# Two heads side by side in the 128 operand rows of the score matmuls

## The edit

QA and KA hold two heads per slot: the 54 rows of an even head at partitions 0 to 53, those of an odd head at 64 to 117. The local attention takes the even heads in its first two groups of four and the odd heads in the other two. The rows of padding are gone, and their loads with them. In the full attention the order on TensorE is now B tile, half an A tile, B tile, the other half, with the B tiles and the half A tiles of one group taken from opposite halves of the rows. B tiles rotate over three PSUM banks, the exponentials have 16 buffers in place of 8, the sums come two blocks of keys later, the copy of each unit's result moves from VectorE to ScalarE, and the loops over units are written out. The weights of the experts have memory of their own and are loaded at the start. ScalarE reorders the q and k weights once per attention.

```diff
-KR = 96
+KR = ROW_PAD
+
+SLOTS = H // 2
+ROW_BASE = (0, 64)
...
+B_BANKS = (4, 5, 7)
+B_ORDER = (0, 2, 1, 3)
+SETS = 4
+AHEAD, TURN_AT, TURN_LEAD = 8, 13, 3
+SLOT_TURN = TURN_AT * HG + 2
+
+
+def b_slot(b):
+    return b if b < SLOT_TURN else b + 2
+
+
+def a_order(heads_odd, heads_even, halves):
+    odd = [(hh, qt, hf) for hf_ in halves for hh in heads_odd for qt in range(4) for hf in hf_]
+    even = [(hh, qt, hf) for hf_ in halves for hh in heads_even for qt in range(4) for hf in hf_]
+    return [x for pair in zip(odd, even) for x in pair]
+
+
+A_TILES = a_order((1, 3), (0, 2), [(0, 1)])
+FIRST_TILES = a_order((1, 3), (0, 2), [(0,), (1,)])
+
+
+def max_col(tile):
+    hh, qt, hf = tile
+    return hh * 8 + qt * 2 + hf
 
...
-        QA = sb("QA", [P, H, T], BF16)
-        KA = sb("KA", [P, H, WK], BF16)
+        QA = sb("QA", [P, SLOTS, T], BF16)
+        KA = sb("KA", [P, SLOTS, WK], BF16)
...
-        ring = sb("ring", [P, 8 * CHUNK + 64])
-        PR = ring[:, 0:8 * CHUNK].rearrange("p (b n) -> p b n", b=8)
+        ring = sb("ring", [P, HG * SETS * CHUNK])
+        PR = ring[:, :].rearrange("p (b n) -> p b n", b=HG * SETS)
...
-        q_kept = nc.dram_tensor("q_kept", [3, HD, H, T], BF16).ap()
-        k_kept = nc.dram_tensor("k_kept", [3, HD, H, WK], BF16).ap()
+        q_kept = nc.dram_tensor("q_kept", [3, 2, HD, SLOTS, T], BF16).ap()
+        k_kept = nc.dram_tensor("k_kept", [3, 2, HD, SLOTS, WK], BF16).ap()
...
+            for dst, name in ((gate, "gate"), (upw, "up"), (down, "down"), (sgate, "sgate"), (sup, "sup"),
+                              (sdown, "sdown"), (router, "router"), (cbias, "cbias"), (spread, "spread")):
+                weight(dst, a[name], w3_in)
+
+            def load_pair(i, half_, slots, loaded):
+
+                q_cols = slice(half_ * T // 2, (half_ + 1) * T // 2)
+                k_cols = (slice(0, PAD + T // 2), slice(PAD + T // 2, WK))[half_]
+                for par in range(2):
+                    rows = slice(ROW_BASE[par] + HD * i, ROW_BASE[par] + HD * (i + 1))
+                    sp.dma_start(QA[rows, slots, q_cols], q_kept[PAIRS[i][0], par, :, slots, q_cols]).then_inc(loaded, 16)
+                    sp.dma_start(KA[rows, slots, k_cols], k_kept[PAIRS[i][1], par, :, slots, k_cols]).then_inc(loaded, 16)
+
             def operands(n):
 
                 if n == 1:
...
-                if n == 0:
-                    sp.dma_start(QA[ROW_BIAS:ROW_BIAS + 3, :, :], a["ones"][:, :, 0:T]).then_inc(rows_in[n], 16)
-                    sp.dma_start(QA[ROW_MAX:KR, :, :], a["zeros"][:, :, 0:T]).then_inc(rows_in[n], 16)
-                    sp.dma_start(KA[ROW_PAD:KR, :, :], a["zeros"][0:KR - ROW_PAD]).then_inc(rows_in[n], 16)
-                    sp.dma_start(KA[ROW_MAX:ROW_MAX + 3, :, :], a["ones"]).then_inc(rows_in[n], 16)
-                else:
-                    sp.dma_start(QA[ROW_MAX:ROW_MAX + 3, :, :], a["zeros"][0:3, :, 0:T]).then_inc(rows_in[n], 16)
-                sp.dma_start(KA[ROW_BIAS:ROW_BIAS + 3, :, :], a[f"kbias{n}"]).then_inc(rows_in[n], 16)
+                    sp.wait_ge(mrow_in[0], 32 * NB)
+                for par in range(2):
+                    base = ROW_BASE[par]
+                    if n == 0:
+                        sp.dma_start(QA[base + ROW_BIAS:base + ROW_BIAS + 3, :, :], a["ones"][:, 0:SLOTS, 0:T])\
+                          .then_inc(rows_in[n], 16)
+                        sp.dma_start(KA[base + ROW_MAX:base + ROW_MAX + 3, :, :], a["ones"][:, 0:SLOTS]).then_inc(rows_in[n], 16)
+                    sp.dma_start(QA[base + ROW_MAX:base + ROW_MAX + 3, :, :], a["zeros"][:, 0:SLOTS, 0:T]).then_inc(rows_in[n], 16)
+                    sp.dma_start(KA[base + ROW_BIAS:base + ROW_BIAS + 3, :, :], a[f"kbias{n}"].rearrange("i (s a) n -> i a s n", a=2)[:, par]).then_inc(rows_in[n], 16)
...
-                for i in range(3):
-                    sp.dma_start(QA[ROW_MAX + i:ROW_MAX + i + 1, :, t * QB:t * QB + nq],
-                                 mrow[16 * i:16 * i + 16, 0:nq]).then_inc(mrow_in[0], 16)
+                for par in range(2):
+                    row = ROW_BASE[par] + ROW_MAX
+                    sp.dma_start(QA[row:row + 3, :, t * QB:t * QB + nq],
+                                 mrow[24 * par:24 * par + 24, 0:nq]).then_inc(mrow_in[0], 16)
...
+            def head_rows(par):
+                return slice(ROW_BASE[par], ROW_BASE[par] + KR)
+
             def a_scores(t, g):
...
-            def a_tile(u, g, k, hh, qt, half_, q0):
-
-                n = u * 32 + k
-                if not isinstance(n, int) or n >= 2:
+            def a_half(u, k, tile, i):
+
+                n, g = u * 32 + k, u % G
+                hh, qt, half_ = tile
+                if i == 0 and n >= 2:
                     pe.wait_ge(a_read[1], n - 1)
-                h = g * HG + hh
-                for i in range(2):
-                    k0 = PAD + half_ * 1024 + i * CHUNK
-                    mm = pe.matmul(ps[:, 2 * (k % 2) + i, :], QA[0:KR, h, bass.ds(q0 + qt * P, P)],
-                                   KA[0:KR, h, k0:k0 + CHUNK], start=True, stop=True)
-                mm.then_inc(a_made[1], 1)
-
-            def b_tile(u, g, kt, hh, q0, last):
-                n = (u * NT + kt) * HG + hh
-                if last and hh >= 2 and kt == 0:
-
-                    pe.wait_ge(a_read[1], NC * G * 32)
-                elif last and kt >= 1:
-
-                    pe.wait_ge(exp_done[1], n - 3)
-                elif not isinstance(n, int) or n >= 2:
-
-                    pe.wait_ge(exp_done[1], n - 1)
-                h = g * HG + hh
-                bank = LAST_BANKS[hh] if last else 4 + hh % 2
-                pe.matmul(ps[:, bank, :], KA[0:KR, h, PAD + kt * P:PAD + (kt + 1) * P],
-                          QA[0:KR, h, bass.ds(q0, CHUNK)], start=True, stop=True).then_inc(b_made[1], 1)
-
-            def sum_tile(u, g, kt):
+                rows, slot = head_rows(hh % 2), 2 * g + hh // 2
+                q0 = u // G * CHUNK + qt * P
+                k0 = PAD + half_ * 1024 + i * CHUNK
+                mm = pe.matmul(ps[:, 2 * (k % 2) + i, :], QA[rows, slot, q0:q0 + P], KA[rows, slot, k0:k0 + CHUNK],
+                               start=True, stop=True)
+                if i == 1:
+                    mm.then_inc(a_made[1], 1)
+
+            def b_tile(u, kt, j):
+
+                b = kt * HG + j
+                slot_ = b_slot(b)
+                before = slot_ - 3
+                if slot_ - SLOT_TURN in (2, 3, 4):
+
+                    if slot_ - SLOT_TURN == 3 and u < NC * G - 1:
+                        pe.wait_ge(mrow_ready[1], u + 2)
+                    before = (SLOT_TURN - 1, SLOT_TURN - 3, SLOT_TURN - 2)[slot_ - SLOT_TURN - 2]
+                elif slot_ > SLOT_TURN:
+                    before -= 2
+                if u or before >= 0:
+
+                    pe.wait_ge(exp_done[1], u * NT * HG + before + 1)
+                g, hh = u % G, B_ORDER[j]
+                rows, slot = head_rows(hh % 2), 2 * g + hh // 2
+                q0 = u // G * CHUNK
+                pe.matmul(ps[:, B_BANKS[slot_ % 3], :], KA[rows, slot, PAD + kt * P:PAD + (kt + 1) * P],
+                          QA[rows, slot, q0:q0 + CHUNK], start=True, stop=True).then_inc(b_made[1], 1)
+
+            def sum_tile(u, kt):
                 pe.wait_ge(exp_done[1], (u * NT + kt + 1) * HG)
                 if kt == 0:
 
                     pe.wait_ge(o_kept[1], u + 1)
                 for hh in range(HG):
-                    mm = pe.matmul(ps[32 * hh:32 * hh + VC, 6, :], V1[:, kt, g * HG + hh, :],
-                                   PR[:, (kt % 2) * HG + hh, :], start=(kt == 0), stop=(kt == NT - 1),
+                    mm = pe.matmul(ps[32 * hh:32 * hh + VC, 6, :], V1[:, kt, u % G * HG + hh, :],
+                                   PR[:, (kt % SETS) * HG + hh, :], start=(kt == 0), stop=(kt == NT - 1),
                                    skip_group_check=True)
                 mm.then_inc(pv_done[1], 1)
 
             def turn_maxima(u):
+
                 pe.wait_ge(mparts_ready[1], u + 1)
-                if not isinstance(u, int) or u >= 1:
-                    pe.wait_ge(mrow_ready[1], u)
-                pe.transpose(ps[:, 7, :].bitcast(BF16)[:, 0:P], mparts[:, :], identb[:, :]).then_inc(mt_made[1], 1)
-
-            A_ALL = [(hh, qt, hf) for hh in range(HG) for qt in range(4) for hf in range(2)]
-
-            AHEAD, TURN_AT = 8, 13
-
-            def unit(qc, g, blocks, final=False):
-
-                u = qc * G + g
-                q0 = qc * CHUNK
-
-                def a_next(k):
-
-                    s = AHEAD + k
-                    g2 = g + 1 + s // 32
-                    over = g2 >= G
-                    if final and over:
-                        return
-                    a_tile(u + 1 + s // 32, g2 % G, s % 32, *A_ALL[s % 32], q0 + (CHUNK if over else 0))
-
-                for kt in blocks:
+                if u >= 1:
```

(167 more changed lines are left out.)

134 lines of the change are left out of this document (52 added, 82 removed).

## The computation

```python
x = x + L0_attn(layernorm(x))   # layernorm inside again; 16 heads of 8, each query sees keys at distance <= 16
x = x + L0_ffn(layernorm(x))
x = x + L1_attn(layernorm(x))   # 16 heads of 8, all 2048 x 2048 scores per head
x = x + L1_ffn(layernorm(x))    # router, 4 of 16 experts, a shared expert

# L1_attn, per head:
score = einsum('bhnd,bhmd->bhnm', q, k) / SCALE + slope[h] * (m - n)     # SCALE = 8 ** -0.5
attn = softmax(score, axis=-1)
out = einsum('bhnm,bhmd->bhnd', attn, v)      # then the output projection Wp and bp
```

## Where the time went without the edit

| | before |
|---|---|
| time, median of 3 runs | 1310.91 us (1281.18 to 1312.2) |
| span of the profiled execution | 1306.2 us |
| TensorE matmuls busy | 1089.8 us (83%), 6450 matmuls |
| VectorE busy | 837.0 us (64%) |
| ScalarE busy | 693.8 us (53%) |
| mean granted TensorE clock | 0.859 |
| DMA bytes | 31.73 MB |
| DMA of zeros to QA and KA, KB | 2880.0 and 2730.0 |

### Its profile

The page is one execution under the profiler, slowest core; times in us unless marked ns, Lnnn a source line. Parts: engine busy times, 40 slices in busy tenths (PEclk is TensorE's granted clock), DMA queues, the critical chain, the costliest instruction groups (busy, mean ns, idle before and its releaser), DMA issues. The chain is left out here.

```text
span 1306.2 us, 20676 instructions
## 1 busy us (share of the span) xinstructions
PE 1089.8 (83%) x6450; PEld 419.0 (32%) x6450; DVE 837.0 (64%) x1714; ACT 693.8 (53%) x1340; POOL 86.0 (7%) x291
## 2 busy tenths in 40 slices
PE   4202699996565499999899999899999999998888
PEld 1102356665230122222222222222222222224556
DVE  6103345547685288888688888688888888823553
ACT  2200233345500277777577777577777777786421
POOL 5000111112300000000000000000000000000100
PEclk8755555577875599999899999899999999999799
DMA  8454530000373000000000000000000000001001
GB/s 200 113 69 74 60 39 3 3 15 1 95 95 75 27 1 1 2 1 1 2 1 1 1 1 1 2 1 1 1 1 1 1 1 1 1 1 41 1 1 33
DMA packets 22244, 31.73 MB, mean 24 GB/s; under 512 B 4863, under 2 KB 16735, under 8 KB 21775
## 3 DMA queue, kind: packets, MB, share of 16 engines
q1 hardware_dynamic: 22165, 30.60, 12.6%
HBM read 22.83 MB, written 7.36 MB: 23 GB/s over the span
## 5 line engine op out<-in xcount | busy, mean ns | idle before, releaser
L1136 DVE TENSOR_REDUCE rawmax<-ps 128x1 f32<-128x1024 f32 x480 | 565.4, 1220 | 168.8 <-PE ps L576 168.2
L917 ACT ACTIVATE ring<-ps 128x512 f32<-128x512 f32 x1024 | 552.5, 596 | 196.4 <-PE ps L593 181.8
L593 PE MATMUL ps<-QA,KA 96*128 (+1 forms) x1024 | 331.8, 388 | 26.3 <-DMA QA<-mrow 18.0
L576 PE MATMUL ps<-KA,QA 96*128 96x512 bf16 x1024 | 281.2, 396 | 39.3 <-DMA KA<-k_kept 26.9
L602 PE MATMUL ps<-ring,V 128*9 128x512 f32 x2048 | 270.3, 600 | 0.6 <-ACT ring L917 0.6
L593 PEld LDWEIGHTS ps<-QA,KA 96*128 96x128 bf16 x1024 | 80.2, 97 | 372.1 <-ACT ring L917 301.8
L1038 DVE CUSTOM_DVE_ANT_0 ring<-ps,maskA 96x128 f32<-96x128 f32 x352 | 80.0, 282 | 127.8 <-PE ps L471 127.8
L576 PEld LDWEIGHTS ps<-KA,QA 96*128 (+1 forms) x1024 | 98.7, 99 | 175.6 <-issue 38.4
L840 ACT ACTIVATE ring<-ps 128x384 f32<-128x384 f32 x88 | 43.2, 491 | 190.1 <-PE ps L487 190.0
L471 PE MATMUL ps<-KA,QA 96*96 96x128 bf16 (+1 forms) x352 | 56.5, 316 | 78.5 <-DMA KA<-k_kept 76.9
L471 PEld LDWEIGHTS ps<-KA,QA 96*96 96x96 bf16 (+1 forms) x352 | 38.9, 186 | 102.5 <-issue 77.4
(11 more groups left out here) (148 smaller groups left out, 701.4 us busy)
## 6 DMA issues: line engine op xcount, KB each, us to landing
KA<-k_kept SPq DMA_DIRECT2D x15, 260.0 KB
QA<-q_kept SPq DMA_DIRECT2D x15, 256.0 KB
q_kept<-big SPq DMA_DIRECT2D x8, 384.0 KB, 11.4
QA<-in_zeros SPq DMA_DIRECT2D x1, 2880.0 KB
KA<-in_zeros SPq DMA_DIRECT2D x1, 2730.0 KB
k_kept<-big SPq DMA_DIRECT2D x6, 384.0 KB, 8.2
QA<-mrow SPq DMA_DIRECT2D x127, 3.0 KB, 1.8
KA<-k_kept SPq DMA_DIRECT2D x3, 390.0 KB
```

Of the source, the lines that this page charges most:

```text
L576: mm = pe.matmul(ps[:, 2 * (k % 2) + i, :], QA[0:KR, h, bass.ds(q0 + qt * P, P)], KA[0:KR, h, k0:k0 + CHUNK], start=True, stop=True)
L593: pe.matmul(ps[:, bank, :], KA[0:KR, h, PAD + kt * P:PAD + (kt + 1) * P], QA[0:KR, h, bass.ds(q0, CHUNK)], start=True, stop=True).then_inc ...
L917: act.activation(PR[:, b, :], ps[:, bank, :], ACT.Exp, scale=HD ** 0.5)\
L1136: v.tensor_reduce(rawmax[:, par, k:k + 1], ps[:, 2 * (k % 2):2 * (k % 2) + 2, :], AX.XY, ALU.max)\
```

## Expected

TensorE was taken to bound the full attention, most of the time, with VectorE the limit after. Savings of 117 us in 15 units, 18 at the start and 5 from early weights make 140: 1311 - 140 = 1171 us, range 1135 to 1225.

## Timing with the edit

New time over old: 0.9167, so faster.

The changed kernel takes 1184.36 us (median of 6, 1174.49 to 1193.69) against 1309.74 us for the kernel before (median of 6, 1281.18 to 1316.33): it is faster, by a ratio of 0.9167 with a 95% interval of 0.9141 to 0.9194. Its executions fall in two groups, near 1175 and near 1193.5 us; the ratio sets the first against the quicker executions of the kernel before (from 1281 us), while both traces are of longer ones (1191.8 and 1306.2 us).

What follows compares the result with a forecast made beforehand.

Steps and rivals of the forecast that it cites:

- the full attention: Fifteen full-attention units: each goes from 48.3 to 40.5 us, 7.8 less, saving 117 us in all.
- the written-out loops: Full attention, slower case: with the more interleaved order they cost 0.15 us per block of 128 keys.
- the limit now: Full attention: VectorE becomes the limit, its 32 reductions of 1.22 us taking 39.0 us per unit.
- score matmuls in opposite halves of the operand rows: Full attention: neighbours run side by side, scores need about 1.0 us per block, TensorE 2.1 us instead of 3.02.
- The start: Ahead of the local attention: padding zeros, 5.6 MB, hold the queue for 30 us; removing them counted as 18 us.
- The local attention: Local attention stage: the forecast's sum holds no term for a change in its own length.
- The last unit: Last unit of the full attention: limited by ScalarE, it stays as it was.
- Early loads of the experts' weights: Experts' weights: loading them early gives 5 us.
- The way to the other side: Full attention: row halves don't overlap, TensorE stays at 3.0 us per block, total 1325 us; chance of slower 0.03.

## Review

### Why the prediction came out right, and where its reasons were wrong

The time was forecast at 1171 us, 1135 to 1225, and is 1184. The sum of 140 us saved stands against 114.4 us between the traces. Term by term:

- **The main cause of the outcome** is the full attention: fifteen units of four heads and 512 queries take 587.8 us in place of 717.3, 129.5 less (117 forecast). The step that counts is from 46.6 to 39.2 us for an undisturbed unit, 7.4 us, or 111 in fifteen. The forecast had 7.8, from 48.3 to 40.5; its 48.3 was a mean over 400 us that held both turns of TensorE's loop. These made two units of the kernel before 54.4 and 54.9 us long, with two stops of TensorE of 2.5 to 3.0 us each and then a granted clock of 0.50 for 6.8 us. With the loops written out they are gone, some 16 us, a gain that no term named; the forecast counted the written-out loops only as a possible cost. No run wrote out the loops alone, so this is read from two traces. VectorE, busy 386 of 400 us with the row maxima, is the limit now, as forecast. The Trainium skill, in "TensorEngine Tiling (Array Packing)", section PSUM Bottleneck, warns that tiling speeds TensorE up but not the emptying of PSUM. By that rule, the trace agrees: VectorE was busy for 159 of 200 us before and for 193 of 200 us after (600 to 800 us).
- **What carries it was named only by half.** The forecast said that TensorE's throughput bounds the unit, and that score matmuls in opposite halves of the operand rows, running side by side, bring it down. They do run side by side: two matmuls of 0.39 us start at the same time, the next pair 0.22 us later. What the forecast left out is the ring of waits: how many B tiles TensorE may have ahead of ScalarE, which the third PSUM bank raises from two to three. With the alternation kept and every B tile held back until the exponential two tiles earlier, all pairs still ran side by side and a unit took 46.1 us, only 0.5 less than the 46.6 of the kernel before: with two tiles ahead, ScalarE runs dry for 0.70 us while TensorE makes the sums, and a faster score matmul only waits longer. (That kernel took 1305.1 us, near the 1308.3 of the kernel before, in part by chance: in its trace start and units were 50 us shorter, the local attention and a last unit of 63.8 us at a low clock 45 us longer.) With the third bank kept and the half A tiles moved beside B tiles of their own half, a unit took 43.1 us and the kernel 1237.7. There one pair per block still ran side by side; without it the unit would take about 46.5 us, an estimate from the 0.22 us between two starts. So each of the two, alone, is worth about half a microsecond per unit or less, the one measured and the other estimated, and both together 7.4. The later sums, the 16 buffers for exponentials and the copy moved to ScalarE stayed in both runs; what they are worth is open.
- **The start:** 18 us forecast, 25.2 measured. The first score matmul comes at 93.4 us in place of 118.6; with 4.8 MB of zeros put back on the queue it came at 113.1 us. The mechanism was right, the term too small: in both traces the first store of the parts is issued at 25 us, but their first load into the operand rows is issued at 61.3 us behind the zeros and at 38.0 us without them.
- **The local attention** was taken as unchanged. It takes 14.2 us longer, so that over half of the early start is given back. The kernel before with 54 rows in place of 96 in these score matmuls alone took 1323.9 us against 1308.3: a group of four heads went from 1.67 to 1.89 us, all of it at the steps between 54-row matmuls and the 128-row mask matmul. "TensorEngine Tiling (Array Packing)", section Key Properties, in the Trainium skill says that a change of tiling mode drains TensorE. By that rule, the trace agrees, if a 54-row matmul runs in another mode than a 96-row or 128-row one, which the profile does not name: the steps cost 0.14 and 0.11 us more here.
- **The last unit** was taken to stay at 31.5 us. In the profile it took 55.2. With three banks and no A tiles beside them its B tiles go at 2.37 us per block in place of 1.97, TensorE idles between, and in the profiled execution the granted clock fell to 0.50 with 3.65 us per block. With four banks in this unit the clock recovered from its dip, the unit took 33.9 us and the kernel 1172.9 us. The order alone does not settle the clock: with the zeros put back the same unit ran at full clock and took 38.8 us. The difference, 16.4 us, is most of the 18.6 us between the changed kernel's own times near 1193.5 and near 1175, whose mean granted clocks are 0.82 and 0.84; but no trace of a 1175 us execution was taken, so that they differ by this is an inference. What decides whether the clock falls there is open.
- **Early loads of the experts' weights** were put at 5 us and gave nothing: everything behind the last exponential takes 113.3 us in place of 113.0.

So the total was near in part by luck: a gain 12.5 us larger than forecast in the units, for which the 16 us of the loop turns alone would do, and 7 us larger at the start met 38 us of losses that were not in the sum, and 5 us that did not come. The way to the other side that the forecast named, that the row halves do not overlap, is refuted by the pairs (its terms, 0.15 us more in each of 240 blocks less 20 us, make 1327 and not 1325 us). Open stay why times of the kernel before spread from 1271 to 1316 us, and what a kernel with neither the alternation nor the deeper waits would cost at full clock.

### What to carry to other kernels

When a producer makes tiles for two consumers in a fixed order, follow the ring of waits for one period (here sum, B tile, exponential, B tile) before counting the producer's throughput: a faster matmul is worth nothing while the ring is the longer one, and a looser ring is worth little while the producer is busy all the time. Here each step alone moved a unit by about half a microsecond or less and both together by 7.4. When an experiment undoes a change, count in its trace what is left of it: one pair in four was. Look for single long units in a mean; two loop turns made 16 us of it. A smaller operand height is not free where full-height matmuls stand between the small ones. Look at the stage in which one consumer falls away: less work for TensorE can go with a lower clock and a longer stage.

### What the runs showed of the hardware that was not expected

- TensorE can stay at a granted clock of 0.50 though the records show it busy without a gap: with both the alternation of halves and the three-deep waits taken out it was busy for 800 of 800 us at 0.50, in blocks of 4.93 us, and the kernel took 1799.7 us (four executions, 1789 to 1804). The two kernels that each undo one of these ran the same stretch at 1.00, with units of 46.1 and 43.1 us in place of 79.8.
- In the changed kernel's last unit the clock fell after 10 us in which TensorE was busy for 7.45, and did not rise in the 48 us after, at 92 to 95% busy; in the run with the zeros put back the same unit was busy 7.7 to 8.1 of 10 us at 1.00 throughout.
- In the kernel before, two stops of TensorE of 2.5 us, with 0.60 us of matmuls between them, went with a granted clock of 0.50 for 6.8 us, and the unit took 54.4 us in place of 46.6.
- Going between 54-row and 128-row matmuls cost 0.14 and 0.11 us at 1.2 GHz, each once per group; with 0.03 us gained at another step a group took 0.22 us more, in 88 groups 88 x 0.22 = 19 us, of which the stage showed 17.9.
